# Unrolled stages of a two-layer transformer kernel put into hardware loops

## What was changed

The Python loops of four stages become loops that the engines' sequencers run, on each engine by itself. A loop variable is then a register, and waits and addresses that depend on it are register expressions. The first or last pass, where it differs, stays outside as straight-line code. The tests on a plain integer replace a comparison with the last index, which a register can't take part in.

```diff
@@ one_ahead (projection, first half of the mix, last feed-forward)
     start(0, 0)
-    for it in range(NCH):
+    with eng.Fori(0, NCH - 1) as it:
         work(it, 0, (it, 1))
-        work(it, 1, (it + 1, 0) if it + 1 < NCH else None)
+        work(it, 1, (it + 1, 0))
+    work(NCH - 1, 0, (NCH - 1, 1))
+    work(NCH - 1, 1, None)
@@ phase_project, sync
-            for it in range(NCH):
+            with sp.Fori(0, NCH) as it:
@@ phase_attention
         def units(eng, body):
-            for grp in range(NG):
-                for b in range(NB):
-                    body(grp, b, index(grp, b) == NG * NB - 1)
+            body(0, 0, False)
+            with eng.Fori(0, NG - 1) as grp:
+                body(grp, 1, False)
+                body(grp + 1, 0, False)
+            body(NG - 1, 1, True)
@@ phase_attention, sync
-            for grp in range(NG - 1):
+            with sp.Fori(0, NG - 1) as grp:
@@ phase_mix, sync; the same in vector (dve.Fori) and tensor (pe.Fori)
-            for it in range(NH // 2):
+            with sp.Fori(0, NH // 2) as it:
@@ phase_mix, vector
-                if it < NCH - 1:
+                if not isinstance(it, int):
                     values(it, b)
@@ phase_mix, tensor
-                if it == NCH - 1:
+                if isinstance(it, int):
@@ phase_ffn, gpsimd; the same in sync (sp.Fori)
-            for it in range(NCH):
+            with pool.Fori(0, NCH) as it:
```

More of the change, by code:

```diff
@@ L1614, in _ @@
                 values(NCH - 1, b)
-            for it in range(NH // 2):
+            with dve.Fori(0, NH // 2) as it:
                 for p in range(2):
@@ L1686, in _ @@
                 pe.wait_ge(v_ready[b], 2 * NCH + 1)
-            for it in range(NH // 2):
+            with pe.Fori(0, NH // 2) as it:
                 for p in range(2):
```

## The computation

```python
h = _layernorm(x) * (1 + ca) + sa
x = x + ga * _L0_attn_ref(h, ...)   # latent attention, 16 heads, causal, rotary part shared by the heads
h = _layernorm(x) * (1 + cb) + sb
x = x + gb * _L0_ffn_ref(h, ...)    # 8 experts, top-2 of a softmax over the sequence
...
h = _layernorm(x) * (1 + ca) + sa
x = x + ga * _L1_attn_ref(h, ...)   # per head a causal Toeplitz matrix from softmax(z) times v
h = _layernorm(x) * (1 + cb) + sb
x = x + gb * _L1_ffn_ref(h, ...)    # token shift, sigmoid(r) * (relu(k)^2 @ W_v)

# _L0_attn_ref
scores = einsum('bqhd,bkhd->bhqk', q, k) + einsum('bqr,bkr->bqk', q_rope, k_rope)[:, None]
w = softmax(where(causal, -inf, scores / scale))
attn = einsum('bhqk,bkhd->bqhd', w, v)
# _L1_attn_ref
roll = zp[:, :, (i - j) % S] * tril
v = einsum('bhij,bjhd->bihd', roll, v)
```

## The kernel as it stood

| What | Value |
|---|---|
| Time, median of 3 runs | 2170.53 us (2167.81 to 2181.55) |
| Time of the profiled execution | 2167.81 us |
| Its span | 2165.8 us |
| TensorE (PE) busy | 1704.2 us, 79% |
| VectorE (DVE) busy | 1197.3 us, 55% |
| ScalarE (ACT) busy | 850.6 us, 39% |
| Instructions in the profile | 32128 |

### Its profile

One profiled execution on the slowest core, in us unless ns is written; L12 is line 12 of the kernel. 1 busy time (PEld: TensorE's weight loads), 2 busy tenths in 40 slices (PEclk: granted clock), 3 DMA queues, 4 the chain that ended last, 5 costly groups with the idle time before them and its releaser, 6 DMA issues. The chain is left out here.

```text
span 2165.8 us, 32128 instructions
## 1 busy us (share of the span) xinstructions
PE 1704.2 (79%) x12628; PEld 842.0 (39%) x12628; DVE 1197.3 (55%) x3101; ACT 850.6 (39%) x1132; POOL 288.3 (13%) x356
## 2 busy tenths in 40 slices
PE   4775268999999999999999266204888977999989
PEld 3332012333333333333333142102444454999556
DVE  3676587877787869686860034301445545101466
ACT  0232034565666666666667114202555513000132
POOL 0000394000000000000000120372222100000011
PEclk8897589999999999999999686656999969999989
DMA  5234942130303030303000220127666300774011
GB/s 173 103 121 137 177 137 72 36 64 26 74 26 74 14 74 26 74 26 74 26 26 26 92 99 0 48 105 155 148 147 153 79 6 3 255 236 134 1 39 49
DMA packets 88969, 180.46 MB, mean 83 GB/s; under 512 B 12530, under 2 KB 61331, under 8 KB 83539
## 3 DMA queue, kind: packets, MB, share of 16 engines
q1 hardware_dynamic: 69072, 109.73, 20.5%
q0 software_dynamic: 18656, 66.31, 9.5%
q10 hardware_dynamic: 1090, 2.36, 0.3%
HBM read 119.38 MB, written 57.85 MB: 82 GB/s over the span
## 5 line engine op out<-in xcount | busy, mean ns | idle before, releaser
L854 ACT ACTIVATE at_pr<-ps 128x1024 f32<-128x1024 f32 (+3 forms) x640 | 546.8, 894 | 346.6 <-PE ps L794 217.6
L888 DVE TENSOR_REDUCE at_mx<-ps 128x1 f32<-128x512 f32 x768 | 488.7, 685 | 168.8 <-PE ps L744 160.5
L791 PE MATMUL ps<-at_sq,at_sk 64*128 64x512 f16 (+3 forms) x2560 | 342.7, 346 | 17.6 <-DMA at_sq<-at_mr 16.9
L744 PE MATMUL ps<-at_sk,at_sq 64*128 64x512 f16 (+3 forms) x1280 | 234.8, 364 | 107.3 <-DMA at_vl<-d_va 40.1
L770 PE MATMUL ps<-at_pr,at_vl 128*32 128x512 f32 (+3 forms) x2560 | 300.0, 541 | 0.1
L885 DVE CUSTOM_DVE_ANT_0 at_seen<-ps,later 128x384 bf16<-128x384 f32 (+3 forms) x512 | 229.1, 486 | 16.0 <-issue 10.7
L794 PE MATMUL ps<-bq,bk 64*128 64x512 f16 (+3 forms) x1280 | 223.3, 346 | 0.0
L744 PEld LDWEIGHTS ps<-at_sk,at_sq 64*128 64x128 f16 x1280 | 61.9, 93 | 400.7 <-DVE at_mx L888 219.6
L791 PEld LDWEIGHTS ps<-at_sq,at_sk 64*128 64x128 f16 x2560 | 112.4, 95 | 124.6 <-ACT at_pr L854 29.3
L1694 PE MATMUL ps<-mi_vn,mi_tz 128*128 128x256 f32 (+15 forms) x1024 | 143.9, 303 | 1.7 <-DMA mi_tz<-d_z 1.7
L1694 PEld LDWEIGHTS ps<-mi_vn,mi_tz 128*128 128x128 f32 x1024 | 141.4, 191 | 4.5 <-issue 2.0
(11 more groups left out here) (238 smaller groups left out, 2082.1 us busy)
## 6 DMA issues: line engine op xcount, KB each, us to landing
mi_tz<-d_z SPq DMA_DIRECT2D x32, 1024.0 KB, 5.1
ex_w<-d_w POOLq DMA_DIRECT2D x23, 768.0 KB, 7.3
d_rows<-at_nil POOLq DMA_DIRECT2D x32, 379.5 KB, 3.0
ex_xr<-d_rows SPq DMA_DIRECT2D x23, 512.0 KB, 9.4
d_va<-pj_va SPq DMA_DIRECT2D x8, 1024.0 KB, 4.0
at_vl<-d_va SPq DMA_DIRECT2D x8, 1024.0 KB, 13.5
d_o<-at_oc POOLq DMA_DIRECT2D x32, 256.0 KB, 2.3
at_pw<-in_w POOLq DMA_DIRECT2D x24, 256.0 KB, 3.2
```

Of the source, the lines that this page charges most:

```text
L744: ins = pe.matmul(ps[:, MAXB + (slot + r) % RING, 0:hi_ - lo], sq[half[r], b, i, 0, qb * P:(qb + 1) * P], sk[half[r], b, i, 0, lo:hi_], st ...
L791: pe.matmul(ps[:, 2 * f + r, off:CH], sk[half[r], b, f, part, k], sq[half[r], b, f, part, q], start=part == 0, stop=False)
L854: act.activation(pr[:, n % 2, f, :, off:CH], ps[:, 2 * f:2 * f + 2, off:CH], ACT.Exp, scale=INV_SCALE).then_inc(exp_done[f], 1)
L888: ins = dve.tensor_reduce(dst, src, AX.X, ALU.max)
```

## Timing with the edit

New time over old: 1.0098, so slower.

The kernel after took 2195.55 us, median of 4 runs (2191.59 to 2199.91), beside 2171.01 us before (2167.81 to 2181.55): a ratio of 1.0098 with a 95% interval of 1.0070 to 1.0126. That is 15 to 27 us slower; the forecast was 75 us slower. The time lies inside the forecast's range, and just inside the outcome "within 1%", which had been given a chance of 0.20.

What follows compares the result with a forecast made beforehand. The prediction took TensorE to set the attention's pace, with VectorE's maxima in a loop with it. It summed 2170.5 + 38 + 28 + 9 = about 2245 us, range 2172 to 2350 us.

Steps and rivals of the forecast that it cites:

- within 1%: Outcome for the whole kernel's time: neither faster nor slower by over 1%; chance 0.20, against 0.74 for slower.
- TensorE's waits: Attention loop: about six register-valued waits a step; a sixteenth of a step, 0.16 us, shows 240 times, 38 us.
- Jumps back: All looped stages: 19 jumps on TensorE leave what was fetched ahead, 1.5 us each, 28 us.
- Short stages: The mix and the short stages' LayerNorm chains get register addresses: about 9 us more.
- The other side: Queues hide register work, code arrives before jumps: about 2170 us, or 2150 if straight code waited for fetches.

## Afterwards

### Why the forecast had the direction and three times the size

The change made the kernel 1% slower, 24.5 us by the medians where 75 were forecast, and two mechanisms in the attention carry most of it. The first is VectorE's register work: every wait that depends on the loop variable needs an operation of 40 ns that the sequencer can start only once the wait ahead of it has passed, and in the attention's 192 diagonal blocks this lies in the cycle in which TensorE waits for VectorE's row maxima and VectorE for TensorE's products. With registers in VectorE's waits alone, all else straight, the six units in question took 7.8 us longer in the trace, 41 ns a diagonal block, and the kernel 1.0057 of its time before (1.0032 to 1.0081). The second is two jumps back over the attention's long body, about 3 us each: across them TensorE's matmuls fell behind those of the kernel before by 4.0 and 3.9 us, and with the same registers but no jumps by 0.9 and 1.0. That is read from traces; 2175.22 us with loops in the attention alone and 2173.18 us with registers and no jumps are too near to show it in the time. A further 3.6 us or so come from address arithmetic ahead of the last feed-forward's normalisations (that stage took 107.7 and 108.1 us in loops, 104.3 on average straight), and 1 to 3 from the mix. These add to 18 to 20 us, within the measured 15 to 27 and short of the 24.5 of the medians.

- **TensorE's waits, 38 us forecast.** This step failed. The forecast took TensorE for the pace-setter of the attention, since it is busy 93% there, and let a sixteenth of a step, 0.16 us, show in every one of 240 steps, as no row priced a register operation. (It also gave the 320 steps about 830 us; their score matmuls run from 287.3 to 1196.7 us, 2.8 us a step, which makes it 0.18 us and 43 us and the miss a little larger.) With registers in TensorE's waits alone the six units became 2.3 us longer, and 1.6 of these were one long stop; its operations take 32 to 65 ns each and hide behind matmuls already queued. What showed was VectorE's, 7.8 us, a fifth of the size. With registers on all engines and no jumps it was 8.2 us besides one stop, so ScalarE's add nothing that shows. The profile before held a sign of it: TensorE's loads waited 188.4 and 121.0 us for VectorE's maxima, so what delays VectorE there can reach TensorE.
- **Jumps back, 28 us forecast for 19 of them at 1.5 us.** The mechanism was right, that a jump leaves what was fetched ahead; the number and the size were not. A loop of three passes jumps twice, so TensorE has 15, and 13 of them go back over short bodies in 0.2 us, under 3 us in all even where nothing hides them. The two over the attention's body cost twice the estimate: at the first 1.97 us of standing still, then 1.20 us more over matmuls most of which ran at the lower clock. Together the two cost 6 us.
- **Short stages, 9 us forecast.** Right as a kind and near in size, though by another path: with all stages but the attention in loops, their jumps included, the kernel took 2165.27 us beside 2160.18, 1 to 11 us more. It was not the mix's matmuls, whose mean stayed at 303 ns, but the last feed-forward's VectorE chain.
- **The other side, that queues hide all of it.** This holds for TensorE and ScalarE and for short bodies, not for VectorE's chains of waits.

The jump follows the length of the body. A fetched instruction is about 64 bytes in this kernel (2.05 MB for 32128), and the records of the first pass of the attention's loop hold some 4,700 instructions of TensorE, which makes 300 KB; 760 of VectorE, 49 KB; and 300 of ScalarE, 19 KB. The first two stalled 3.4 to 4.1 us at the jump, ScalarE about 0.3. With a hint that announces the jump at the top of each pass, TensorE's branch fell to 1.35 and 1.87 us and nothing was lost across it, so the stall is the fetching of code. The mix's head loop has 128 matmul records and 128 loads a pass, 16 KB, and jumped in 0.2 us. The Trainium skill, "Advanced Engine Details and Errata", section ISA Cache, gives 128 KB of instruction cache for TensorE and 32 KB for the others, in lines of 16 KB; the trace agrees, as just the bodies beyond those sizes paid. The same page of the Trainium skill, section Control Flow Timing, puts a compare-and-branch at about 108 ns; here it was 83 ns where it fell through, 207 to 239 ns where it jumped over a short body and up to 4087 ns over a long one, and the measurement decides.

What stays open is the longer waits, 1.84 to 2.41 us in place of 1.2, at single unit starts: they differ from trace to trace, and why the transfer waited for came later in one than in another was not tried. Nor was it shown why the clock fell behind some of them and not behind others, and how much of the timed runs' difference lies in that: their mean granted clock was 0.891 to 0.894, and 0.899 in the one execution with a trace, which took 2178.26 us.

### What to carry to other kernels

Before a stage is put into a hardware loop, find the chain in which one engine waits twice in a row before it starts something, and on which another waits: each wait on the loop's variable adds one register operation there, 40 ns long on VectorE and up to 0.16 us later for what it starts, while TensorE with its full queue hid over 700 of them. Keep the loop's body short: bodies of 16 and 19 KB jumped in 0.2 to 0.3 us here, those of 49 and 300 KB stalled. (A prefetch hint took the loss at the jump away, but the kernel was no faster, 2175.41 us beside 2175.22, as as much was lost elsewhere.) Look at the granted clock behind the jump, as a stop can cost TensorE a second time there. And compare a long kernel stage by stage: an untouched stage that moved by 10 us hid half of this result in the two spans.

### What the runs showed of the hardware

- A jump back over a body of about 300 KB stopped TensorE's sequencer for 3.6 to 4.1 us, and one of about 49 KB VectorE's for 3.4 to 3.6 us; over a short body TensorE's takes 0.2 us. With the hint the long one takes 1.35 to 1.87 us and VectorE's pass starts 0.6 us after the branch.
- Behind a stop of TensorE of 3.13 us the granted clock was 0.57 over the next 4 us. At unit starts it held after idle times of 1.15 and 1.26 us, but of the longer ones it fell after those of 1.84 and 2.10 us and held after those of 1.90 and 2.41.
- One register operation takes 32 ns on TensorE's sequencer, 35 on ScalarE's and 40 on VectorE's; a fused one took 37 to 117 ns on these three.
